# The 0/1 matrix of an expert stage from small comparisons with a per-partition scalar, and the stage run one step ahead

### What does this kernel compute?

```python
# x: (4096, 128) tokens; E = 64 experts, K = 8 per token, CAP = 128 slots per expert
topk_idx, topk_w = _route(x, gate_weight, e_bias)     # groups, then the best 8 experts
...
xe = jnp.zeros((E, CAP, H), x.dtype).at[sorted_e, pos].set(tok_sorted, mode='drop')
h = silu(einsum('ech,efh->ecf', xe, w1)) * einsum('ech,efh->ecf', xe, w3)   # f = 64
ye = einsum('ecf,ehf->ech', h, w2)
vals = where(pos < CAP, ye[sorted_e, pos_c], 0)
out = segment_sum(vals * flat_w[:, None], flat_t, num_segments=T)
shared = silu(x @ shared_gate.T) * (x @ shared_up.T) @ shared_down.T
return out + shared
```

### What was edited?

The one-hot of a step is made by one comparison for each of 4 token tiles and each expert: 128 columns of slot numbers against one number per partition. For that, `slot_of` is f32 instead of a two-byte type. `turn_x` is split into `place_x`, the products with the one-hot, and `turn_x`, the rest. And the order of all three engines' programs is new: everything but placing runs one step ahead instead of two, the one-hot two steps ahead instead of three, and VectorE's products of a step come before its next one-hot, the weighing of the same step behind that.

```diff
--- before.py
+++ after.py
@@ -217,7 +217,7 @@
         x_parts = after_hot[:, 0:PARTS * TILES * DIM].rearrange("p (k i d) -> p k i d", k=PARTS, i=TILES)
         wv = after_hot[:, PARTS * TILES * DIM:PARTS * TILES * DIM + TILES * EXPERTS * 2 * PARTS].rearrange(
             "p (i e n) -> p i e n", i=TILES, e=EXPERTS)
-        after_wv = after_hot[:, PARTS * TILES * DIM + TILES * EXPERTS * 2 * PARTS:]
+        after_wv = after_hot[:, PARTS * TILES * DIM + TILES * EXPERTS * 2 * PARTS:].bitcast(F32)
         slot_of = after_wv[:, 0:TILES * EXPERTS].rearrange("p (i e) -> p i e", i=TILES)
         slot_c_i = O[:, 0, :].bitcast(I32)
         wv32 = xc.rearrange("p (j n) -> p j n", j=2)
@@ -851,7 +851,7 @@
             last_positions()
             run_job("epilogue", BATCHES, END_JOBS[-1])
 
-            def turn_x(s, u):
+            def place_x(s, u):
                 n = experts_of(s)
                 if s >= 2:
                     wait_next(pe, x_copied, s - 1)
@@ -863,6 +863,9 @@
                         pe.matmul(S[:, u % 2, 0:n * CAP], x_parts[:, k, i, :],
                                   one_hot[:, u % 4, i, 0:n, :].rearrange("p e c -> p (e c)"),
                                   start=k == 0 and i == 0, stop=False)
+
+            def turn_x(s, u):
+                n = experts_of(s)
                 wait_next(pe, slots_loaded[u % 4], loads_of(s, u))
                 for i in range(n):
                     mm = pe.matmul(S[:, u % 2, i * CAP:(i + 1) * CAP], slots_in[:, u % 4, i * REC:i * REC + DIM],
@@ -914,27 +917,28 @@
             pe.wait_ge(exp_done, CHUNKS * BATCHES)
             pe.wait_ge(weights_loaded, 16 * 3)
 
+            place_x(0, 0)
             turn_x(0, 0)
+            up_step(0, 0)
             find_rows(0, 0)
-            up_step(0, 0)
+            place_x(1, 1)
             turn_x(1, 1)
-            find_rows(1, 1)
-            down_step(0, 0)
-            up_step(1, 1)
-            down_step(1, 1)
-            turn_x(2, 2)
-            find_rows(2, 2)
-            up_step(2, 2)
-            turn_x(3, 3)
-            up_step(3, 3)
+            for s in range(EARLY_STEPS):
+                down_step(s, s)
+                if s + 1 == EARLY_STEPS:
+                    turn_x(s + 1, s + 1)
+                find_rows(s + 1, s + 1)
+                up_step(s + 1, s + 1)
+                if s + 2 <= EARLY_STEPS:
+                    place_x(s + 2, s + 2)
             for s in range(EARLY_STEPS, STEPS):
-                if s + 2 < STEPS:
-                    turn_x(s + 2, s + 2)
+                if s + 1 < STEPS:
+                    place_x(s + 1, s + 1)
+                    turn_x(s + 1, s + 1)
                 down_step(s, s)
                 if s + 1 < STEPS:
                     find_rows(s + 1, s + 1)
-                if s + 2 < STEPS:
-                    up_step(s + 2, s + 2)
+                    up_step(s + 1, s + 1)
 
 
         @block.scalar
@@ -1068,17 +1072,13 @@
                 wait_next(act, sigmoid, 2 * s + 1)
                 nc.scalar.activation(e, e, ACT.Exp, scale=-1.0).then_inc(sigmoid, 1)
 
-            for s in range(EARLY_STEPS):
-                copy_x(s, s)
-                exp_step(s, s)
+            copy_x(0, 0)
+            exp_step(0, 0)
+            for s in range(STEPS):
                 sigmoid_step(s, s)
-            for s in range(EARLY_STEPS, EARLY_STEPS + 2):
-                copy_x(s, s)
-            for s in range(EARLY_STEPS, STEPS):
-                exp_step(s, s)
-                sigmoid_step(s, s)
-                if s + 2 < STEPS:
-                    copy_x(s + 2, s + 2)
+                if s + 1 < STEPS:
+                    copy_x(s + 1, s + 1)
+                    exp_step(s + 1, s + 1)
 
             def last_rsqrt(q, u):
 
@@ -1577,14 +1577,15 @@
             def one_hot_step(s, u):
 
                 n = experts_of(s)
-                full = [P, TILES, n, CAP]
                 if s == 0:
                     wait(dve, post, post_at(BATCHES - 1, "slot"))
                 if s >= 4:
                     wait(dve, found_done, s - 3)
-                own = slot_of[:, :, STEP_FIRST[s]:STEP_FIRST[s + 1]].unsqueeze(3).to_broadcast(full)
-                v.tensor_tensor(one_hot[:, u % 4, :, 0:n, :],
-                                slot_c[:, :].unsqueeze(1).unsqueeze(1).to_broadcast(full), own, ALU.is_equal).then_inc(hot, 1)
+                for i in range(TILES):
+                    for e in range(n):
+                        own = slot_of[:, i, STEP_FIRST[s] + e:STEP_FIRST[s] + e + 1]
+                        ins = v.tensor_scalar(one_hot[:, u % 4, i, e, :], slot_c[:, :], own, None, ALU.is_equal)
+                ins.then_inc(hot, 1)
 
             split_x(p, t)
             post_scores("epilogue", BATCHES, p, t)
@@ -1644,25 +1645,14 @@
                                     weight[:, u % 4, i:i + 1], None, ALU.mult).then_inc(weighted, 1)
 
             take_weights(0, 0)
-            add_one(0, 0)
-            one_hot_step(2, 2)
-            silu_step(0, 0)
-            take_weights(1, 1)
-            weigh_step(0, 0)
-            one_hot_step(3, 3)
-            add_one(1, 1)
-            one_hot_step(4, 4)
-            silu_step(1, 1)
-            weigh_step(1, 1)
-            for s in range(EARLY_STEPS, STEPS):
+            for s in range(STEPS):
                 add_one(s, s)
-                if s + 3 < STEPS:
-                    one_hot_step(s + 3, s + 3)
-                take_weights(s, s)
-                if s > EARLY_STEPS:
-                    weigh_step(s - 1, s - 1)
                 silu_step(s, s)
-            weigh_step(STEPS - 1, STEPS - 1)
+                if s + 2 < STEPS:
+                    one_hot_step(s + 2, s + 2)
+                weigh_step(s, s)
+                if s + 1 < STEPS:
+                    take_weights(s + 1, s + 1)
 
             def last_half(q):
 
```

### What does the profiler show before the change?

The page is one execution under the profiler, slowest core; times in us unless marked ns, Lnnn a source line. Parts: engine busy times, 40 slices in busy tenths (PEclk is TensorE's granted clock), DMA queues, the critical chain, the costliest instruction groups (busy, mean ns, idle before and its releaser), DMA issues.

```text
span 572.2 us, 9696 instructions
## 1 busy us (share of the span) xinstructions
PE 423.2 (74%) x3462; PEld 189.7 (33%) x3476; DVE 370.7 (65%) x1151; ACT 364.6 (64%) x486; POOL 368.7 (64%) x374
## 2 busy tenths in 40 slices
PE   3799998998998998998998896455899979620000
PEld 3233233233233233333333221234566646510000
DVE  7533868868868868778777385897278746330095
ACT  2699989988989989989989996111132312200056
POOL 3500002777777777777777777788548888888554
PEclk9799999999999999999999999667799979755555
DMA  3599961111001001000001000010645654434697
GB/s 92 158 231 270 349 263 33 51 33 43 18 2 28 8 0 27 5 3 25 5 2 25 3 1 23 2 51 14 127 94 87 114 86 59 36 36 37 131 283 201
DMA packets 71769, 43.68 MB, mean 76 GB/s; under 512 B 11858, under 2 KB 70963, under 8 KB 71328
## 3 DMA queue, kind: packets, MB, share of 16 engines
q1 hardware_dynamic: 51744, 36.18, 22.7%
q0 software_dynamic: 19968, 6.75, 10.1%
HBM read 21.27 MB, written 41.24 MB: 109 GB/s over the span
## 4 chain that ended last, share of the span: by engine, by line
DVE 29%; PE 29%; ACT 16%; issue 9%; DMA 9%; POOL 7%; DVEq 0%; ACTq 0%; POOLq 0%; SPq 0%
ACT large L1001 11%; PE PV L743 8%; POOL sums L588 7%; DMA sums<-centred,target 6%; PE S L727 6%; PE M L645 3%; PE S L863 2%; DVE LR L1261 2%; ACT OT L988 2%; PE M L674 2%; DVE left L1358 1%; PE M L668 1%; PE S L894 1%; DVE last_stats L1682 1%; PE S L868 1%
## 5 line engine op out<-in xcount | busy, mean ns | idle before, releaser
L571 POOL DMA_INDIRECT records<-rec,index x224 | 232.6, 1039 | 138.6 <-DVE index L1404 69.9
L1001 ACT ACTIVATE large<-S,shift 128x1024 f32<-128x1024 f32 x256 | 273.4, 1125 | 22.6 <-PE S L727 20.4
L743 PE MATMUL PV<-large,V 128*9 128x512 f32 x1024 | 135.5, 602 | 0.0
L588 POOL DMA_INDIRECT sums<-centred,target x64 | 109.3, 1708 | 31.2 <-issue 13.7
L727 PE MATMUL S<-LR 64*128 64x512 bf16 x512 | 100.2, 390 | 13.4 <-ACT large L1001 9.1
L727 PEld LDWEIGHTS S<-LR 64*128 64x128 bf16 x512 | 24.7, 93 | 154.7 <-ACT large L1001 98.2
L1053 ACT COPY AK<-S 128x512 f32<-128x512 f32 (+1 forms) x17 | 9.5, 561 | 82.5 <-PE S L868 82.5
L863 PE MATMUL S<-large 128*128 128x512 bf16 (+1 forms) x190 | 47.3, 405 | 4.6 <-issue 2.6
L1261 DVE COPY LR<-M 128x1024 bf16<-128x1024 bf16 x49 | 33.4, 682 | 16.9 <-PE M L645 16.9
L1586 DVE TENSOR_TENSOR large<-slot_c,large 128x2048 bf16<-128x2048 bf16 (+1 forms) x17 | 36.9, 2169 | 0.0
L1088 ACT ACTIVATE last_log<-last_moments,eps 128x4 f32<-128x4 f32 x8 | 2.4, 295 | 45.2 <-DVE last_moments L1685 45.2
(11 more groups left out here) (207 smaller groups left out, 666.2 us busy)
## 6 DMA issues: line engine op xcount, KB each, us to landing
records<-blank SPq DMA_DIRECT2D x1, 6176.0 KB, 30.6
large<-sums SPq DMA_DIRECT2D x24, 256.0 KB, 5.3
X<-records SPq DMA_DIRECT2D x15, 386.0 KB, 3.6
sums<-blank SPq DMA_DIRECT2D x2, 2112.0 KB
large<-L_ffn_w_dram SPq DMA_DIRECT2D x2, 2048.0 KB, 11.0
records<-rec,index POOLq DMA_INDIRECT x224, 2.1
X<-L_attn_x_dram SPq DMA_DIRECT2D x8, 256.0 KB, 2.9
w2s<-L_ffn_w_dram SPq DMA_DIRECT2D x1, 2048.0 KB, 17.5
```

The costliest lines, as they stand in the source:

```text
L571: pool.indirect_dma_start(records, bass.IndirectOffsetOnAxis(ap=index[:, i * TOP + k:i * TOP + k + 1], axis=0), rec[:, i, :], None, bounds ...
L588: pool.indirect_dma_start(sums[n % SUMS], bass.IndirectOffsetOnAxis(ap=target[:, u, i:i + 1], axis=0), ye[:, u, i, :], None, bounds_check= ...
L743: mm = pe.matmul(PV[g % 2][32 * i:32 * i + VCOLS, :], V[:, b % 2, 2 * c + k, QUAD * g + i, :], E[:, u % 2, i, k, :], start=c == 0 and k == ...
L1001: nc.scalar.activation(E[:, u % 2, 2 * (i // 2):2 * (i // 2) + 2, i % 2, :], S[:, 2 * (n % 2):2 * (n % 2) + 2, :], ACT.Exp, bias=shift[:, ...
```

### How fast was the old version?

| what | value |
|---|---|
| median of 3 runs | 574.12 us (571.05 to 578.31) |
| the profiled execution | 573.9 us, span 572.2 us |
| PE busy | 423.2 us (74% of the span) |
| DVE busy | 370.7 us (65%) |
| ACT busy | 364.6 us (64%) |
| POOL busy | 368.7 us (64%) |
| line 588, the 64 adds | 109.3 us of POOL, mean 1708 ns |
| line 1586, the 17 one-hots | 36.9 us of DVE, mean 2169 ns |

### What was predicted before the run?

It took POOL, issuing 64 indirect adds 1.85 us apart, as the bound. Scatters 5.0, POOL's early wait 8.1 and stalls 8.1 make 21.2 us, taking the profiled 573.9 to 552.7; forecast 553, range 546 to 564.

### Did it help?

Faster: a run takes 3.8% less time than it did.

| | before | changed |
|---|---|---|
| median | 575.23 us (571.05 to 578.31, 4 runs) | 553.11 us (551.30 to 553.76, 4 runs) |
| profiled execution, its span | 573.9 us, 572.2 us | 553.05 us, 550.8 us |

The ratio of the changed kernel to the one before is 0.9615, 95% interval 0.9547 to 0.9683: 3.9% faster, where 553 us was predicted.

What follows compares the result with a forecast made beforehand.

Steps and rivals of the forecast that it cites:

- The price of the comparisons: On VectorE: 16 small comparisons 0.17 us apart take 2.7 us, 0.5 more than the old one-hot occupied VectorE.
- the train: On VectorE: the row of small comparisons that makes one step's one-hot, put at 2.7 us.
- The price to POOL: POOL's adds are held only to the end of the instruction in flight: 2.0 us instead of 10.1, gaining 8.1.
- holds: Time POOL's adds last beyond their usual 1.55 us, stalled behind VectorE's one-hots; 2.0 us expected to remain.
- a train holds POOL as one: Rival: POOL finds no opening within a step's row of comparisons, so stalls of 10 or 11 us stay: 563, chance 0.10.
- Before the adds: POOL's last scatters, less stalled behind one-hots, end about 5.0 us sooner, at 393.0 instead of 398.0.
- The hole: POOL's 8.80 us wait ahead of expert 6's add: about 1 left, 8.1 us gained; rival that it stays: 561, 0.08.
- TensorE's clock: Rival: TensorE's idle time in each step lowers its clock, slowing the stage: 577, or 600 if down throughout; chance 0.05.
- To the end: POOL's adds from expert 8: start 411.9, 55 intervals 101.9, stalls 2.0, so the last add at 515.8 instead of 537.0.
- waits for weighed rows after 415 us: Sign against the prediction: it is wrong if POOL waits for weighed rows after that time.
- step by step sum: The gain at the last add, 21.2 us: 5.0 from scatters, 8.1 from POOL's early wait, 8.1 from stalls.

Runs made afterwards that it cites:

- e7_fewer_adds: The changed kernel without the adds of experts 48 to 55, everything else done: 545.38 us.
- e6_two_trains: The changed kernel with each step's row of comparisons made twice, the first time into a buffer that nothing reads: 576.38 us.
- e8_long_one_input: The changed kernel with one more comparison, 2048 columns against a per-partition scalar, ahead of each step's comparisons, into an unread buffer: 555.45 us.
- e3_small_two_input: The changed kernel with each of the 16 comparisons of 128 columns given two SBUF inputs instead of a per-partition scalar: 563.54 us.
- e1_big_new_order: The changed kernel, new order and split kept, but each step's one-hot made by one large two-input comparison as before: 575.03 us, ratio to before 1.003.
- e2_small_old_order: The kernel before with only the small comparisons and f32 slots, in the old order: 563.89 us, ratio 0.986.
- e4_four_two_input: The changed kernel with four two-input comparisons of 512 columns in place of the 16 small ones: 555.24 us.
- e10_best: The changed kernel with the four record-splitting instructions made per token tile, and step 3's weighing put ahead of step 5's one-hot: 553.02 us.
- e5_place_joined: The changed kernel with the products against the one-hot issued directly in front of the turn, as before the split: 552.38 us.

### Why was the prediction right?

**What bounds the kernel.** Right: POOL, with 1.55 + 0.30 us per add; the sum in the table shows it, and e7_fewer_adds goes the same way, for 7.7 us of the 14.8 of its eight adds.

**The price of the comparisons.** Right: 0.16 us apart (0.17 predicted), 2.68 us the train (2.7). That it makes VectorE slower and doesn't show was right too behind expert 8, up to the 7.4 us that e6_two_trains passed; ahead of expert 8 a longer train does show, as e8_long_one_input has it. The rule against small instructions of the Trainium skill's page "VectorE: DVE Perf Modes" (section on the TRN2 errata) holds in kind, 6.8 us of VectorE's busy time, and decides nothing here.

**The price to POOL.** Predicted 2.0 us of holds left, measured 0.12. The direction was right and the size was too careful. The working behind it, that POOL is held to the end of the instruction in flight and not of the train, is right for these comparisons and wrong as a rule for all: e3_small_two_input has short ones that hold it to the train's end. The rival that a train holds POOL as one, 563, is just what two-input comparisons did (563.54, e3_small_two_input); it was the wrong one for the comparisons of this change. The Trainium skill's page "SBUF — State Buffer", section "Who interferes with whom", has the two-port, single-source kind as one that locks GpSimd out on both sides, and the two-input kind as one that contends with a GpSimd instruction that reads SBUF. The trace of e8_long_one_input agrees as to the first: its long comparison held adds at their start and also 1.03 us after it, which the two-input one-hot of e1_big_new_order didn't. Short instructions of that kind held POOL by 0.05 us at most, and some of them lasted longer instead (576 ns for 246). What the rule would not lead one to expect is e3_small_two_input, where a row of two-input instructions of 0.28 us held one add for 1.66 us. The measurement decides.

**Before the adds.** Predicted 5.0 us, measured 4.6 (393.4 for 398.0). In the trace of this kernel the stage itself started 0.9 us later, so that other scatters met the one-hot and the record's instructions than the ones I had laid out.

**The hole.** Expert 6 was predicted at 405.1, or a little later for the adds before it, and started at 406.27, behind those adds; expert 8 at 411.9, measured 411.79. The order as the cause was right, but the prediction also put the hole down to the late load of step 2's records, and this was wrong: in the kernel before, TensorE waited 0.60 us for them and 5.78 us for the products of step 1, which lay behind the two one-hots on VectorE, and with the load out of the way the hole only grew (e2_small_old_order). VectorE's step was put at 6.6 us and is 6.15: pieces had been rounded up, and the overlap of 0.08 us between instructions left in.

**TensorE's clock.** The rival had the stage slower through falls of the clock in each step's idle time. The windows from 412 to 490 us show 1.00 and 0.99, so this didn't happen. One sum in that rival is rough: with 6 us of work a step at the full clock and 11 at the low one, a step of 7.4 us is reached when 0.28 of the work runs low, which is 0.42 of the time and not half. The clock does act at the start, for the placing of step 3. TensorE had stood for the records 1.38 us in the changed kernel and 1.90 in e4_four_two_input, and the placing took 2.80 and 2.88 us; it had stood 1.99 us in e10_best and 2.32 in e7_fewer_adds, and it took 4.09 and 4.58. No run changed that idle time by itself. Expert 8 came 0.9 and 2.9 us later in these two, in the second also because the scatters ended 1.3 us later.

**To the end.** Predicted 515.8 us for the last add, measured 516.0. That it is so near is in part luck: the 1.9 us of holds that didn't come and the 2.25 us of waits that hadn't been foreseen cancel. The gain of 21.0 us is 4.6 from the scatters, 8.6 between their end and expert 8, and 7.8 behind expert 8, where 10.0 us of holds went and 2.25 of waits came. The prediction had named waits for weighed rows after 415 us as a sign that it is wrong, and three waits there bear that name. But the rows had been there for 6.7 us at 436.87, 12.0 at 448.98 and 13.6 at 490.07, so the sign isn't met; what is left is the landing of the add three before. That landing isn't in the trace for these three. In e5_place_joined it is for such a wait: an add issued at 454.86 landed 6.16 us later (the median is 3.4), and POOL's add started 0.74 us behind it. There, and ahead of the waits at 436.87 and 448.98, SP had issued a record load of 386 KB within 1.2 us of that add; ahead of 490.07 it had not. That the load slows the landing is argued from the times, not tested.

**Where the step by step sum misleads.** It adds 5.0, 8.1 and 8.1 us as if each belonged to an edit. e1_big_new_order and e2_small_old_order show that they don't: alone the order gives 0 and the comparisons 10 us, both together 21 to 22. In the new order the comparisons are worth 18 us of holds, not 8, and in the old order the earlier scatters are worth 1.3 us of 5, since most of the rest goes into the hole. Both single runs came out worse than the expectations made from this sum, by 10 and by some 4 us.

### What carries over to other kernels?

When the bound is an engine that issues many short things, look at its timeline for instructions that last longer than their kind, and lay the other engines over them: 10 us of this kernel stood there under a busy time that looked like work. A shared resource that holds one engine until another's instruction ends can lock the two in phase, so a better order may give everything back in holds, as it did in e1_big_new_order. So undo each half of a change before its gain is put down to one. And a VectorE instruction in many short pieces can be right though it costs VectorE more, if its neighbour on POOL is the bound and VectorE has room up to POOL's step.

### What did the runs show of the hardware?

- An indirect DMA of POOL that starts within a VectorE comparison with two SBUF inputs is held for what is left of that comparison, less 0.1 us: it lasts 3.57 us for 1.55 when 2.15 us of a comparison of 2.28 are left (kernel before), and 1.87 under one of 0.68 (e4_four_two_input). One that had begun 1.02 us before a one-hot of 2.28 us wasn't held (e1_big_new_order).
- Sixteen such of 128 columns, 0.20 us apart, held an add for 1.18 us, to the end of the train, if it started 2.0 us into it, and not if it started 0.2 us into it; in that trace the change comes between 1.2 and 1.5 us (e3_small_two_input). I have no explanation for the difference.
- Comparisons of 128 two-byte columns with a per-partition f32 scalar start every 0.16 us and held adds by 0.05 us at most. Instead some of the comparisons lasted up to 576 ns for 246, without making the train longer than 2.85 us (changed kernel).
- A comparison of 2048 two-byte columns with a per-partition scalar takes 0.74 us. It held an add that started 0.18 us into it by some 0.45 us, and two that had begun 1.0 us before it by 0.30 (e8_long_one_input).
- TensorE's placing of step 3 took 2.80 us at a granted clock of 0.89, 4.09 at 0.51 (e10_best), and 4.58 at 0.50 (e7_fewer_adds; the first two show 11 of the 12 products).
- Adds that meet nothing start every 1.85 us; from issue to landing the median is 3.3 us (changed kernel), and 6.16 was seen (e5_place_joined).
